# Key norms broadcast through DRAM, and softmax sums as accumulator outputs of ScalarE

**Trace summary.** One profiled execution on the slowest core, in us unless ns is written; L12 is line 12 of the kernel. 1 busy time (PEld: TensorE's weight loads), 2 busy tenths in 40 slices (PEclk: granted clock), 3 DMA queues, 4 the chain that ended last, 5 costly groups with the idle time before them and its releaser, 6 DMA issues. The chain is left out here.

```text
span 10140.8 us, 156224 instructions
## 1 busy us (share of the span) xinstructions
PE 6380.9 (63%) x50624; PEld 3634.1 (36%) x50624; DVE 4287.9 (42%) x9059; ACT 3885.0 (38%) x7910; POOL 2651.9 (26%) x2280
## 2 busy tenths in 40 slices
PE   7999999955555555555555555555555555555555
PEld 3444444423333333333333333333333333333333
DVE  5666666633333333333333333333333333333333
ACT  3555554533333333333333333333333333333333
POOL 2111111122222222222222222222222222322222
PEclk9999999977777777777777777777777777777777
DMA  3333333334444444444444444444444444444443
GB/s 71 64 64 64 66 63 63 64 55 39 39 39 38 45 45 38 38 38 45 43 39 38 40 46 46 39 39 39 39 48 41 38 40 39 47 40 38 38 38 42
DMA packets 175759, 465.91 MB, mean 46 GB/s; under 512 B 37356, under 2 KB 53612, under 8 KB 168732
## 3 DMA queue, kind: packets, MB, share of 16 engines
q1 hardware_dynamic: 173340, 453.94, 42.6%
q10 hardware_dynamic: 1536, 0.40, 0.0%
HBM read 122.55 MB, written 29.11 MB: 15 GB/s over the span
## 5 line engine op out<-in xcount | busy, mean ns | idle before, releaser
L1341 PE MATMUL b_pt<-ident,probs 128*128 128x128 f32 x3072 | 584.6, 320 | 2610.4 <-POOL probs L1048 2610.4
L1102 ACT ACTIVATE probsT<-b_pt 128x512 f32<-128x512 f32 x768 | 458.5, 597 | 3682.0 <-PE b_pt L1341 3680.5
L1178 DVE TENSOR_REDUCE psums<-probs 128x4 f32<-128x512 f32 (+1 forms) x768 | 469.6, 611 | 3212.9 <-ACT probs L1121 3103.4
L1121 ACT ACTIVATE probs<-b_sc,nb,rq 128x96 f32<-128x96 f32 (+1 forms) x3072 | 1110.8, 444 | 1037.5 <-DVE nb L1246 1036.8
L1341 PEld LDWEIGHTS b_pt<-ident,probs 128*128 128x128 f32 x3072 | 372.7, 157 | 2743.4 <-POOL probs L1048 2635.2
L1048 POOL TENSOR_TENSOR probs<-probs,rsums 128x512 f32<-128x512 f32 (+1 forms) x768 | 716.8, 933 | 2194.0 <-DVE rsums L1183 2192.9
L1017 POOL TENSOR_TENSOR qT<-qT,rot_p 128x1024 f32<-128x1024 f32 x192 | 450.5, 2346 | 3209.8 <-DMA rot_p<-rot_s 3209.8
L437 ACT ACTIVATE eT<-b_e 128x512 f32<-128x512 f32 (+1 forms) x1664 | 907.4, 594 | 977.1 <-PE b_e L755 971.9
L510 DVE CUSTOM_DVE_ANT_0 junk<-b_s,mq 128x1024 bf16<-128x1024 f32 (+1 forms) x1024 | 999.4, 990 | 456.9 <-PE b_s L737 413.4
L1208 DVE TENSOR_TENSOR rot_s<-b_qk,rot_tab 128x512 f32<-128x512 f32 x768 | 526.5, 686 | 763.4 <-ACT sq L1131 763.4
L1394 PE MATMUL b_qk<-xs,weights 128*128 128x256 f32 x3072 | 812.3, 402 | 44.2 <-POOL xs L1040 20.1
(11 more groups left out here) (128 smaller groups left out, 9157.9 us busy)
## 6 DMA issues: line engine op xcount, KB each, us to landing
rot_p<-rot_s SPq DMA_DIRECT2D x768, 256.0 KB, 2.4
rkb<-rn_k SPq DMA_DIRECT2D x768, 128.0 KB, 17.0
k_op<-k_scr SPq DMA_DIRECT2D x576, 100.1 KB
k_scr<-kp SPq DMA_DIRECT2D x48, 400.2 KB, 3.6
ctxT<-in_ctx SPq DMA_DIRECT2D x17, 800.5 KB, 18.6
weights<-in_ffn_w SPq DMA_DIRECT2D x24, 512.0 KB, 4.9
q_op<-q_scr SPq DMA_DIRECT2D x144, 64.0 KB
mt<-in_mask_k SPq DMA_DIRECT2D x17, 416.0 KB, 20.0
```

Of the source, the lines that this page charges most:

```text
L1121: last = nc.scalar.activation(probs[:, t, k % 2, 2 * e + h, c0:P], b_sc[:, 512 * e + h * w:512 * e + (h + 1) * w], ACT.Exp, bias=nb[:, k % ...
L1341: last = nc.tensor.transpose(b_pt[:, i * P:(i + 1) * P], probs[:, t, u % 2, i, :], ident[:, :])
```

**Old kernel.**

- median of 3 runs: 10139.23 us (10133.4 to 10156.67)
- the profiled execution: 10142.71 us, its span 10140.8 us
- granted TensorE clock, mean of the span: 0.811
- busy: PE, PEld: 6380.9 us (63%), 3634.1 us (36%)
- busy: DVE, ACT, POOL: 4287.9 us (42%), 3885.0 us (38%), 2651.9 us (26%)
- moved by DMA: 465.91 MB, mean 46 GB/s

**Task.**

```python
def l2norm(t):
    return t / jnp.maximum(jnp.linalg.norm(t, axis=-1, keepdims=True), 1e-12)
def attn_layer(x, Wqkv, qs, ksc, Wo):            # 16 heads of 64
    q, k, v = split_heads(x @ Wqkv)
    q = l2norm(q) * qs
    k = l2norm(k) * ksc
    q = q * cos * scale + rotate_half(q) * sin * scale
    k = k * cos / scale + rotate_half(k) * sin / scale
    sim = einsum(q, k of this window and the one before) * 8.0
    attn = softmax(where(mask, -max, sim), -1)
    return (attn @ v).reshape(b, n, 1024) @ Wo
for i in range(6):
    x = attn_layer(shift_tokens(x), ...) + x
    x = ffn_layer(shift_tokens(x), ...) + x
```

**Patch.** The norms no longer go from 8 single partitions straight to 64 partitions each in eight transfers. Two small transfers write them to a scratch in DRAM (2 x 4 x 512); once these have landed, two transfers read each half, one contiguous row of 2048 numbers, into 64 partitions. The semaphore counts follow (`rkb_in` 32 instead of 128), and ScalarE's next write of `rn_k` waits for the small writes (`rk_out`) instead of the broadcast. In the softmax, each of the four exponentials of a unit also writes its row sum as the accumulator output; VectorE's sum over the probabilities and its semaphore are left out, and the reciprocal follows the exponentials directly.

```diff
@@ -960,12 +960,13 @@
                     wait_apart(sp, sp_passed, s["rnk_ready"], count("rnk_ready", n, 1))
 
                     wait_apart(sp, sp_passed, s["kn_ready"], count("kn_ready", n, 0))
-                    for c in range(4):
-                        for e in range(2):
-                            src = rn_k[32 * c + e:32 * c + e + 1, :]
-                            sp.dma_start(rkb[e * DH:(e + 1) * DH, c, :],
-                                         src.unsqueeze(1).to_broadcast([1, DH, 512])
-                                         ).then_inc(s["rkb_in"], 16)
+                    for e in range(2):
+                        sp.dma_start(rk_scr[e], rn_k[e:P:32, :]).then_inc(s["rk_out"], 16)
+                    wait_apart(sp, sp_passed, s["rk_out"], count("rk_out", n, 32))
+                    for e in range(2):
+                        src = rk_scr[e].rearrange("c t -> (c t)").unsqueeze(0)
+                        sp.dma_start(rkb[e * DH:(e + 1) * DH, :, :].rearrange("p c t -> p (c t)"),
+                                     src.to_broadcast([DH, 2048])).then_inc(s["rkb_in"], 16)
                     swap(3)
                 if begin is not None and not isinstance(layer, int):
                     last = layer * NB - 1
@@ -1019,7 +1020,7 @@
 
                 def scale_keys(i):
                     n, p = A[0], A[2]
-                    pool.wait_ge(s["rkb_in"], count("rkb_in", n, 128))
+                    pool.wait_ge(s["rkb_in"], count("rkb_in", n, 32))
                     pool.wait_ge(s["sum_ready"], count("sum_ready", n, i + 1))
                     dst = kT[:, p, 4 * i:4 * i + 4, :].rearrange("p j t -> p (j t)")
                     nc.gpsimd.tensor_tensor(dst, dst, rkb[:, 2 * i:2 * i + 2, :].rearrange("p c t -> p (c t)"), ALU.mult
@@ -1086,7 +1087,7 @@
                                          scale=LN_SCALE).then_inc(s["ln_ready"], 1)
                     act.wait_ge(s["ln_ready"], count("ln_ready", n, i + 1))
                     if i == 0:
-                        act.wait_ge(s["rkb_in"], count("rkb_in", n, 0))
+                        act.wait_ge(s["rk_out"], count("rk_out", n, 0))
                     else:
                         act.wait_ge(s["rqt_done"], count("rqt_done", n, 0))
                     nc.scalar.activation(dst[:, :], ln_n2[:, :], ACT.Exp, bias=eps_c[:, 2:3],
@@ -1120,7 +1121,8 @@
                             for h in range(2):
                                 last = nc.scalar.activation(
                                     probs[:, t, k % 2, 2 * e + h, c0:P], b_sc[:, 512 * e + h * w:512 * e + (h + 1) * w],
-                                    ACT.Exp, bias=nb[:, k % 2, e, h:h + 1], scale=rq[:, p, t, j0 + h, e:e + 1])
+                                    ACT.Exp, bias=nb[:, k % 2, e, h:h + 1], scale=rq[:, p, t, j0 + h, e:e + 1],
+                                    accum_out=psums[:, k % 2, 2 * e + h:2 * e + h + 1])
                         last.then_inc(s["exp_ready"], 1)
                     if A and k < 4:
                         n = A[0]
@@ -1173,11 +1175,8 @@
                                           b_o[:, :].rearrange("p (j t) -> p j t", j=4)).then_inc(s["o_kept"], 1)
 
                 def sums(row, u):
-                    n, t = row[0], u // 4
+                    n = row[0]
                     dve.wait_ge(s["exp_ready"], count("exp_ready", n, u + 1))
-                    nc.vector.tensor_reduce(psums[:, u % 2, :], probs[:, t, u % 2, :, C0[t]:P], AX_X, ALU.add
-                                            ).then_inc(s["psum_ready"], 1)
-                    dve.wait_ge(s["psum_ready"], count("psum_ready", n, u + 1))
 
                     dve.wait_ge(s["pn_ready"], count("pn_ready", n, u - 1))
                     nc.vector.reciprocal(rsums[:, u % 2, :], psums[:, u % 2, :]).then_inc(s["rsum_ready"], 1)
@@ -1463,6 +1462,7 @@
         identb = ctx.enter_context(nc.sbuf_tensor("identb", [P, P], BF16))
         x1_scr = nc.dram_tensor("x1_scr", [P, NB, S], F32, kind="Internal").ap()
         xn_scr = nc.dram_tensor("xn_scr", [P, NB, S], F32, kind="Internal").ap()
+        rk_scr = nc.dram_tensor("rk_scr", [2, 4, 512], F32, kind="Internal").ap()
         ident_ready = ctx.enter_context(nc.semaphore("ident_ready"))
         with nc.Block() as block:
             @block.gpsimd
```

More of the change, by code:

```diff
@@ L767, in _, with ffn_phase @@
             rows(pe, iteration)
-def ffn_phase(nc, xn_scr, x1_scr, ident, identb, ins, out, NB, DEPTH):
+def ffn_phase(nc, xn_scr, x1_scr, rk_scr, ident, identb, ins, out, NB, DEPTH):
     with ExitStack() as ctx:
@@ L826, in ffn_phase @@
         per = dict(xs_ready=2, qk_done=8, sq_ready=8, rots_ready=8, rotc_ready=8, swap0_in=64, swap1_in=64,
-                   norm_done=2, ln_ready=2, rn_ready=2, rnk_ready=1, rkb_in=128, rqt_done=1, rq_ready=2,
+                   norm_done=2, ln_ready=2, rn_ready=2, rnk_ready=1, rk_out=32, rkb_in=32, rqt_done=1, rq_ready=2,
                    sum_ready=4, kn_ready=2, v_done=6, v_kept=6,
-                   scores_done=8, max_ready=8, nb_ready=8, exp_ready=8, psum_ready=8, rsum_ready=8, pn_ready=8,
+                   scores_done=8, max_ready=8, nb_ready=8, exp_ready=8, rsum_ready=8, pn_ready=8,
                    pt_done=8, pt_kept=8, o_done=8, o_kept=4, wo_done=2, x1_ready=1, xs1_ready=2, mu_done=1,
@@ L834, in ffn_phase @@
                      swap0_in="sp", swap1_in="sp", norm_done="pe", ln_ready="act", rn_ready="act", rnk_ready="pool",
-                     rkb_in="sp", rqt_done="pe", rq_ready="dve", sum_ready="pool", kn_ready="pool",
+                     rk_out="sp", rkb_in="sp", rqt_done="pe", rq_ready="dve", sum_ready="pool", kn_ready="pool",
                      v_done="pe", v_kept="act", scores_done="pe", max_ready="dve", nb_ready="dve", exp_ready="act",
-                     psum_ready="dve", rsum_ready="dve", pn_ready="pool", pt_done="pe", pt_kept="act", o_done="pe",
+                     rsum_ready="dve", pn_ready="pool", pt_done="pe", pt_kept="act", o_done="pe",
                      o_kept="dve", wo_done="pe", x1_ready="dve", xs1_ready="pool", mu_done="pe", xc_ready="dve",
@@ L1477, in build @@
         cross_phase(nc, x1_scr, xn_scr, ident, identb, ins, NB)
-        ffn_phase(nc, xn_scr, x1_scr, ident, identb, ins, out, NB, DEPTH)
+        ffn_phase(nc, xn_scr, x1_scr, rk_scr, ident, identb, ins, out, NB, DEPTH)
 def rotary_tables():
```

**Estimate beforehand.** The prediction took the broadcast of the inverse key norms, with the last swap queued behind it, as the bound. It summed 10139 - 2400 + 150 = 7890 us, somewhat less for TensorE's clock: 7850 us, range 7550 to 8350.

**Outcome.** Faster: a run takes 27.8% less time than it did.

The changed kernel takes 7312.2 us (median of 4 runs, 7309.59 to 7334.15) against 10136.31 us before (median of 4, 10130.63 to 10156.67): a ratio of 0.7216, 95% interval 0.7199 to 0.7233. That is 2824 us less, or 29.4 us for each of the 96 iterations.

A forecast was written before the change was run, and what follows sets the result against it.

The forecast's parts named there:

- What bounds the stage: Before TensorE's transposes: everything waits for the broadcast of inverse key norms and the last rotation swap queued behind it, 27.47 us idle.
- about 25 us of the 27.2 go: Stall per iteration: norms and last swap in near 5023 instead of 5048, TensorE on near 5028; 96 x 25 = 2400 us saved.
- The feared case: Read back from DRAM: 64 reads of one 8 KB stretch no faster than one SBUF partition; about 10800 us, slower 0.04.
- The clock, put at 40 us: TensorE's clock no longer dropping in the stall: somewhat less than the summed 7890 us, so 7850 us predicted.
- 150 to 300 us back: Softmax on ScalarE: accumulator outputs lengthen 32 exponentials, 3 to 6 us per iteration; score matmuls pass on perhaps half as loss.

**Why the prediction was right in its cause and wrong in its size.**

The main cause of the outcome: before the change the inverse key norms were spread by transfers that each read one row in one SBUF partition 64 times, and this ran at 27 to 28 GB/s even while all engines stood idle; everything behind it waited, 27.2 us of idle TensorE in each of 96 iterations. With the route through DRAM alone the kernel took 7369.3 us against 10161.7, and TensorE's wait before the transposes was 2.8 us in the whole run instead of 2610.4. That the single source of each row and not SBUF, the row size or the number of transfers was at fault is shown by a kernel that kept eight transfers of 2 KB rows from SBUF, but read each row from 16 partitions that held copies: it took 7321.3 us, its pieces landing in 2.5 us instead of 17.0. A kernel that read DRAM in the same eight pieces took 7356.3 us.

The view of the kernel before by stretches of 5 us (busy us of PE, PEld, DVE, ACT, POOL, each with its count; granted clock as a share; DMA share; GB/s) shows the stall and the clock around it:

```profile
5025.00:5030.00 5.00, 0.98 (x18) 0.56 (x18) 2.87 (x9) 1.25 (x3) 0.00 (x0) 0.59 0.87 40
5030.00:5035.00 5.00, 0.00 (x0) 0.00 (x0) 0.00 (x0) 0.00 (x0) 0.00 (x0) 0.50 0.91 27
5035.00:5040.00 5.00, 0.00 (x0) 0.00 (x0) 0.00 (x0) 0.00 (x0) 0.00 (x0) 0.50 0.92 28
...
5050.00:5055.00 5.00, 1.12 (x5) 1.13 (x6) 0.00 (x0) 0.00 (x0) 5.00 (x4) 0.50 0.00 0
5055.00:5060.00 5.00, 5.00 (x43) 2.66 (x43) 0.73 (x3) 2.97 (x7) 3.47 (x5) 0.83 0.00 2
```

The DMA engines are 91% busy and move 27 GB/s: a queue that is busy, not idle, at a small rate. The Trainium skill, "SBUF — State Buffer", section "Door 1: The DMA port swizzle", has partitions in groups behind 16 ports and measures 27.6 GB/s for a transfer that reaches one of them; the trace agrees with its 27 to 28. By that page all eight rows of norms lay behind two ports, and the order of the eight transfers used one of them at a time. Whether the limit sits in the port or in the single partition, the runs here do not tell apart: the spread copies changed both.

Point by point:

- **What bounds the stage: right.** The prediction took the broadcast, and the last rotation swap behind it on the same queue, to be what everything waits for. GpSimd's wait for the swaps before the qT additions fell from 3209.8 to 611.5 us.
- **When the transfers are in: the failed step behind "about 25 us of the 27.2 go".** The prediction priced the megabyte at twice the 4.9 us of a lone 512 KB weight load, 10 us, put 2 to 3 us for the write before it, and had norms and swap in 14.5 us after the first issue (5008.54 to 5023). With GpSimd's three operations (5.4 us) that is 19.9, while TensorE is occupied until 17.9 us after that issue by the scores of that step and the wait before them; so it left some 2 us of the stall. In the iteration shown after, the write took 2.4 us, as expected, but GpSimd began after 10.9 us and was through after 16.3, while the scores lasted until 17.6. The two reads were under way together: each half landed 6.3 us after its issue (median), and both within about 7.3 us of the first issue (median of the 96 iterations). So nothing of the stall was left, only one iteration in 96 waits there at all, and 2608 us went instead of 2400. The feared case, that 64 reads of one 8 KB stretch are slow, did not come.
- **The clock, put at 40 us: 125 us, or 209 with the DRAM route alone.** In the stall the granted clock is at 0.50, the lower of its two levels (1.2 against 2.4 GHz), and it is still 0.50 to 0.83 while TensorE restarts. TensorE's busy time, for the same 50624 matmuls, fell from 6380.9 us to 6171.9 with the DRAM route alone, and to 6255.5 with the full change. The prediction left the clock out of its sum and took 40 us off the result for it.
- **"150 to 300 us back" for the accumulators: wrong in sign.** Put in alone, with the old broadcast, they made the kernel 101 us faster (10060.97 against 10161.71); on top of the DRAM route they are worth about 37 us. The failed step looked at ScalarE's side alone and said that VectorE's reduction does not set the step.

The clock shows most in the value matmuls: twelve in an iteration, four of them right behind the stall and its transposes. The first line is theirs before the change; the other two are stretches of 5 us of the kernel after, at the place where the stall was (columns as above):

```profile
L1405 PE MATMUL b_qk<-weights,xs 128*128 128x512 f32 x1152 | 795.3, 822 | 45.8 <-ACT v L1143 21.6
...
5025.00:5030.00 5.00, 2.26 (x33) 1.36 (x30) 0.63 (x2) 3.20 (x12) 5.00 (x4) 1.00 0.00 0
5030.00:5035.00 5.00, 5.00 (x37) 2.79 (x30) 2.61 (x8) 3.65 (x12) 3.47 (x4) 0.66 0.00 0
```

Their mean fell from 822 ns to 674 with the DRAM route alone, but only to 749 with the full change. The stall is gone, yet TensorE still idles 2.74 us before the scores of that step, and the mean granted clock in the 5 us behind this wait is 0.66. With the DRAM route alone that wait is 2.4 us. The four transposes behind the wait took 1.1 us, as after the stall, and not the 0.66 us of the full clock, in 95 of 96 iterations before, in 42 with the DRAM route alone and in 74 with the full change (counted in one trace of each). So, on top of the DRAM route, the accumulators cost 84 us of busy time while they saved some 100 us of idle time. The wait grew by 0.36 us, as much as four exponentials did; that the lower clock follows from it is likely, but no run changed the wait alone.

The accumulator's two sides, first the kernel before (timeline of ScalarE and VectorE, two different units):

```profile
5009.43 1.50 ACT L1121 ACTIVATE probs<-b_sc,nb,rq 128x128 f32<-128x128 f32 x4 [2.07 <-DVE nb L1246]
...
5094.13 0.67 DVE L1178 TENSOR_REDUCE psums<-probs 128x4 f32<-128x512 f32 x1
5094.84 0.18 DVE L1183 RECIPROCAL rsums<-psums 128x4 f32<-128x4 f32 x1
5094.93 0.69 DVE L1172 COPY oT<-b_o 128x512 f32<-128x512 f32 x1
5095.54 0.55 DVE L1237 TENSOR_REDUCE nmax<-b_sc 128x4 f32<-128x384 f32 x1
```

and the kernel after:

```profile
5000.28 0.45 ACT L1122 ACTIVATE probs<-b_sc,nb,rq 128x128 f32<-128x128 f32 x1
5000.62 0.20 ACT L1122 ACTIVATION_READ_ACCUMULATOR probs<-b_sc,nb,rq 128x1 f32 x1
...
5001.92 0.22 ACT L1122 ACTIVATION_READ_ACCUMULATOR probs<-b_sc,nb,rq 128x1 f32 x1
...
5017.87 0.17 DVE L1182 RECIPROCAL rsums<-psums 128x4 f32<-128x4 f32 x1
5017.95 0.66 DVE L1174 COPY oT<-b_o 128x512 f32<-128x512 f32 x1
5018.53 0.55 DVE L1236 TENSOR_REDUCE nmax<-b_sc 128x4 f32<-128x384 f32 x1
```

Four exponentials took 1.50 us; with their reads they take 1.86 (5000.28 to 5002.14), 0.36 more. VectorE reaches the maximum of the next unit 0.66 us after it turns to the old one, instead of 1.41, so 0.75 us earlier. Exponentials, maximum and the next exponentials form one loop through the units of an iteration, and the loop got shorter by more than it got longer: ScalarE's wait for the maxima fell from 1015.6 us with the DRAM route alone to 674.9 with both changes, 341 us, while its busy time grew by 275. That the reduction stood in this loop is read from the order of the rows; that the exchange pays is measured by the two runs. With the accumulators alone TensorE's busy time fell by 108 us (to 6273.0) while its idle time rose by 23; how much of those 101 us is clock and how much shorter steps is not separated.

The sum, from the two profiled executions: the span is 2808 us shorter, 2608 of it idle time before the transposes, 125 busy time and 75 other idle time of TensorE. Against the prediction's 2400 for the stall, 40 for the clock and 150 lost to the accumulators, that is 208, 85 and 225 us more. All three point the same way; the range reached 300 us below the forecast, and together they are over 500.

**What to carry to other kernels.**

A transfer that copies one SBUF partition to many can keep all DMA engines busy and still move under 30 GB/s; look at the GB/s beside the DMA share. Reading the row from a DRAM scratch, or from copies that a matmul of the same size lays into several partitions, moved the same megabyte here about five times as fast (some 39 us from the first issue to the last landing before, 7 to 9 in the kernels without the stall). When you price a transfer by the row of another one, ask whether that one was alone: two halves under way together took 7.3 us, not twice 4.9. When a stall goes, add what TensorE's clock gives back from rows at either level, and look for a smaller wait at the same place that keeps the clock low.

**What the runs showed that was not expected.**

- A row sum by accumulator output is an instruction of its own on ScalarE: 202 ns each by the page, but it overlaps with its neighbours, and a unit of four exponentials grew by only 0.36 us.
- 64 reads of one 8 KB stretch of DRAM were as fast as an ordinary load: 512 KB landed in 6.3 us with a second one beside it (the weight loads of the same size took 6.2 in that execution), and 101 MB more out of HBM did not show in the time (7312.2 us against 7321.3 for the kernel that read the norms from SBUF).
- Sixteen source partitions in SBUF, each read four times, were a little faster per piece than DRAM (128 KB in 2.5 us against 3.1).
- A wait of 2.7 us, a tenth of the stall, was followed by the lower clock in three of four iterations; the accumulators, which took idle time out of the loop, lost most of that gain there.
- With the accumulators alone the steps became shorter and the stall longer (2655.7 us against 2610.4): part of a gain on an engine is swallowed by a transfer that starts and lands by itself.
